# Mixture-of-experts weights split and loaded expert by expert, with tiles gated on their own expert

### What is the reference?

```python
rn = (xf - mu) * rsqrt(var + EPS) * ln_gamma + ln_beta
probs = softmax(rn @ gate_w.T)                  # 8 experts
rw, sel = top_k(probs, 2)
comb = sum(one_hot(sel, 8) * rw[..., None], axis=1)
h = gelu(einsum('nc,efc->enf', xf, w1))         # w1: 8 x 512 x 256
y = einsum('enf,ecf->enc', h, w2)               # w2: 8 x 256 x 512
out = einsum('enc,ne->nc', y, comb)

x = x + 0.5 * moe(layernorm(x))
x = x + attention(layernorm(x))
x = x + 0.5 * moe(layernorm(x))
```

### What does the change do?

In the first MoE the 16 chunks go by expert (w1, w2 in turn), and their loads start when the input has landed. ScalarE makes four high parts and VectorE four low parts within the routing; the other twelve chunks are split in the first twelve tiles, one in each, by ScalarE and VectorE. GpSimd and TensorE make no low parts. Each of the first 14 tiles waits with a value from a table (`need`) for its own expert's weights, the 15th for all. The second MoE loads the weights of two experts at its start and the other six when `moe_xf` has been stored and the sums' start value has been issued. Sixteen tiles of each MoE are written out ahead of the loop instead of four, the parts are stored from the 16th tile on in 1 MB pieces, the identity matrix is made first on GpSimd, and the constant terms of the logits are made behind the last scores instead of ahead of the first.

```diff
 STAGED = 3
+SPLIT_FIRST = 4
+GATED = 14
+WRITTEN_OUT = 16
...
     def pool(self, pool):
         c = Steps(pool, self.const)
+        c.did(pool.memset(self.ident[:], 0.0))
+        c.settle()
+        c.did(pool.affine_select(out=self.ident[:], in_=self.ident[:], compare_op=ALU.not_equal, fill=1.0,
+                                 base=0, pattern=[[-1, P]], channel_multiplier=1))
+        assert c.k == self.IDENT
...
     def vector(self, dve):
+        dve.wait_ge(self.const, self.CLEARED)
+        dve.wait_ge(self.small, 48)
+        for k in range(KC):
+            dve.tensor_scalar(self.gw_gamma[:, k, 0:E], self.gw[:, k, :], self.gamma[:, k:k + 1], None, ALU.mult)\
+               .then_inc(self.beta_ready, 1)
+
+    def vector_rest(self, dve):
         dve.wait_ge(self.const, self.CONSTS)
-        dve.wait_ge(self.small, 48)
...
+        if self.from_kept:
+            for e in range(self.HELD_BACK):
+                self.load_expert(sp, e)
+            for g in range(GROUPS):
+                sp.wait_ge(self.xf_stored[g % len(self.xf)], 16 * (g // len(self.xf) + 1))
+            store_sums()
+            for e in range(self.HELD_BACK, E + 2):
+                sp.wait_ge(self.kept_in[e % 2], 64 * (e // 2))
+                sp.sem_inc(self.expert_in, 1)
+                if e < E:
+                    self.load_expert(sp, e)
+        else:
+            sp.wait_ge(c.x_rows[c.QUARTERS - 1], 16)
+            for n in range(STAGED):
+                self.load_chunk(sp, n)
+            for n in range(STAGED, SPLIT_FIRST + STAGED):
+                sp.wait_ge(self.lo_done, n - STAGED + 1)
+                self.load_chunk(sp, n)
+            store_sums()
+            for n in range(SPLIT_FIRST + STAGED, 2 * E):
+                sp.wait_ge(self.lo_done, n - STAGED + 1)
+                self.load_chunk(sp, n)
             self.keep_weights(sp)
...
+    def load_expert(self, sp, e):
+
+        cut = slice(e * WE, (e + 1) * WE)
+        for p in range(4):
+            sp.dma_start(self.parts[p][:, cut].bitcast(F32), self.kept[p][:, cut]).then_inc(self.kept_in[e % 2], 16)
...
     def load_chunk(self, eng, n):
-        eng.dma_start(self.m.staged[n % STAGED][:], self.chunk(n)).then_inc(self.staged_in[n % STAGED], 16)
...
+        src = self.c.ins[("w1", "w2")[n % 2]]
+        eng.dma_start(self.m.staged[n % STAGED][:], src[:, n // 2 * WE:(n // 2 + 1) * WE])\
+           .then_inc(self.staged_in[n % STAGED], 16)
...
+        for n in range(self.KEPT):
             p, e = n % 4, n // 4
-            cut = slice(e * WE, (e + 1) * WE)
-            sp.wait_ge(self.y_done, 2 * n + 1)
+            cut = slice(2 * e * WE, 2 * (e + 1) * WE)
+            sp.wait_ge(self.y_done, 3 * n + WRITTEN_OUT)
             sp.dma_start(self.kept[p][:, cut], self.parts[p][:, cut].bitcast(F32)).then_inc(self.kept_out, 16)
...
+    def high_part(self, act, n):
+
+        m, (w, cut) = self.m, self.there(n)
+        act.wait_ge(self.staged_in[n % STAGED], 16 * (n // STAGED + 1))
+        act.activation(w[0][:, cut], m.staged[n % STAGED][:], ACT.Copy).then_inc(self.hi_done, 1)
+
+    def low_part(self, dve, n):
+
+        m, (w, cut) = self.m, self.there(n)
+        dve.wait_ge(self.hi_done, n + 1)
+        dve.tensor_tensor(w[1][:, cut], m.staged[n % STAGED][:], w[0][:, cut].bitcast(F32), ALU.subtract)\
+           .then_inc(self.lo_done, 1)
...
-        for g in range(2):
+        normalise(0)
+        if not self.from_kept:
+            self.high_part(act, 0)
+            self.high_part(act, 1)
+        else:
+            normalise(1)
+        weigh()
+        if not self.from_kept:
+            for n in range(2, SPLIT_FIRST):
+                self.high_part(act, n)
+                normalise(n - 1)
+        for g in range(2 if self.from_kept else SPLIT_FIRST - 1, GROUPS):
             normalise(g)
...
-        if not self.from_kept:
-            low_parts(range(done, self.BY_POOL))
...
+            elif not self.from_kept:
+                c.vector_rest(dve)
         shift(c.QUARTERS - 1)
...
         dve.sem_inc(self.shifted, 1)
+        if not self.from_kept:
+            for n in range(2):
+                self.low_part(dve, n)
         dve.wait_ge(self.ex_ready, 1)
...
         dve.tensor_tensor(m.logits[:], m.logits[:], m.eq[:], ALU.add).then_inc(self.comb_ready, 1)
+        if not self.from_kept:
+            for n in range(2, SPLIT_FIRST):
+                self.low_part(dve, n)
         dve.wait_ge(self.ranked, 1)
...
+        if self.from_kept:
+            do(dve.tensor_scalar(m.need[:], m.wsel[:, 0:GATED], float(E + 1), None, ALU.add))
+        else:
+            do(dve.tensor_scalar(m.need[:], m.wsel[:, 0:GATED], 2.0, float(2 * E + 2), ALU.mult, ALU.add))
...
+            if g == GROUPS:
+                fixed()
             if g >= 3:
                 by_token(g - 3)
...
-        if not self.from_kept:
-            pe.wait_ge(self.minus_ready, 1)
-            for n in range(self.BY_POOL, self.BY_POOL + self.BEFORE_RANKS):
-                low_part(n)
         pe.wait_ge(self.chosen_ready, 1)
...
-        if not self.from_kept:
-            for n in range(self.BY_POOL + self.BEFORE_RANKS, 2 * self.NCH):
-                low_part(n)
-            pe.wait_ge(self.lo_left, 2 * self.NCH - self.BY_POOL)
...
-        self.wait_weights(pe)
         pe.wait_ge(self.ids_ready, 1)
...
-        for j in range(-1, 4):
+        for j in range(-1, WRITTEN_OUT):
             body(0, j, (j >= 0, j >= 1, True, j >= 2))
-        with eng.Fori(0, (NS - 5) // ROUND) as n:
+        with eng.Fori((WRITTEN_OUT - 4) // ROUND, (NS - 5) // ROUND) as n:
...
                 off = pe.value_load(m.woff[0:1, bass.ds(j, 1)], min_val=0, max_val=(E - 1) * WE)
+                ready, last = (self.expert_in, E) if self.from_kept else (self.lo_done, 2 * E)
+                if isinstance(j, int) and j < GATED:
+                    pe.wait_ge(ready, pe.value_load(m.need[0:1, j:j + 1], min_val=1, max_val=last))
+                elif isinstance(j, int) and j == GATED:
+                    pe.wait_ge(ready, last)
                 pe.wait_ge(self.xt_lo, j + 1)
...
                 act.activation(m.ht[o][0][:], tb[o][:], ACT.Copy).then_inc(self.ht_hi, 1)
+            if not self.from_kept and isinstance(j, int) and j + 1 + SPLIT_FIRST < 2 * E:
+                self.high_part(act, j + 1 + SPLIT_FIRST)
...
                    .then_inc(self.y_ready, 1)
+            if not self.from_kept and isinstance(j, int) and 0 <= j < 2 * E - SPLIT_FIRST:
+                self.low_part(dve, j + SPLIT_FIRST)
```

More of the change, by code:

```diff
@@ L47 @@
 STAGED = 3
+SPLIT_FIRST = 4
+GATED = 14
+WRITTEN_OUT = 16
+assert (WRITTEN_OUT - 4) % ROUND == 0
 class Steps:
@@ L127, in __init__ @@
         self.waited = sem("waited")
-    CONSTS = 14
+    CONSTS, IDENT, CLEARED = 14, 2, 3
     def sync(self, sp):
@@ L141, in pool @@
         c = Steps(pool, self.const)
+        c.did(pool.memset(self.ident[:], 0.0))
[3 more added lines that the diff above has]
+        assert c.k == self.IDENT
+        c.did(pool.memset(self.gw_gamma[:], 0.0))
+        assert c.k == self.CLEARED
         c.did(pool.memset(self.minus_half[:], -0.5))
-        c.did(pool.memset(self.ident[:], 0.0))
         c.did(pool.memset(self.before[:], 1.0))
@@ L147, in pool @@
         c.did(pool.memset(self.ones_f[:], 1.0))
-        c.did(pool.memset(self.gw_gamma[:], 0.0))
         c.did(pool.memset(self.fresh[:], 1.0))
@@ L157, in pool @@
         c.settle()
-        c.did(pool.affine_select(out=self.ident[:], in_=self.ident[:], compare_op=ALU.not_equal, fill=1.0,
-                                 base=0, pattern=[[-1, P]], channel_multiplier=1))
         c.did(pool.affine_select(out=self.before[:], in_=self.before[:], compare_op=ALU.is_gt, fill=0.0,
@@ L171, in vector @@
                               ALU.mult, ALU.add).then_inc(self.beta_ready, 1)
-        for k in range(KC):
-            dve.tensor_scalar(self.gw_gamma[:, k, 0:E], self.gw[:, k, :], self.gamma[:, k:k + 1], None, ALU.mult)\
-               .then_inc(self.beta_ready, 1)
         dve.tensor_scalar(self.at_zero[:], self.token[:], 0.0, 0.25, ALU.is_equal, ALU.mult).then_inc(self.beta_ready, 1)
@@ L193, in __init__ @@
         self.ids = sb("ids", [P, NS], I32)
+        self.need = sb("need", [P, GATED], I32)
         self.landed = sb("landed", [P, NS + 1], I32)
@@ L208, in __init__ @@
             self.by_expert = [sb(f"by_expert{i}", [P, 2 * P], F32) for i in range(2)]
-            self.minus = sb("minus_ident", [P, P], F32R)
             self.fixed = sb("fixed", [P, 2, E], F32)
@@ L250 @@
 class Moe:
[L257 to L263, removed]
+    KEPT = 2 * E
+    HELD_BACK = 2
     def __init__(self, core, mem, tag, sums, kept, from_kept):
@@ L268, in __init__ @@
         self.kept, self.from_kept = kept, from_kept
+        assert WE == KC * GT * P
         self.parts = [*mem.w1, *mem.w2]
@@ L280, in __init__ @@
         if from_kept:
-            self.kept_in = sem("kept_in")
```

(86 more changed lines are left out.)

### What does the profiler show before the change?

How to read it: one execution, slowest core, us unless ns; L and a number is a source line. 1 busy time by engine, 2 the same in 40 slices (tenths; PEclk the granted TensorE clock), 3 DMA queues, 4 the chain that set the end, 5 groups by cost and what they waited for, 6 DMA issues and landing times.

```text
span 1441.7 us, 30310 instructions
## 1 busy us (share of the span) xinstructions
PE 1234.3 (86%) x8740; PEld 996.6 (69%) x8741; DVE 882.2 (61%) x2258; ACT 744.1 (52%) x1895; POOL 699.4 (49%) x599
## 2 busy tenths in 40 slices
PE   5449999999459999989999999999978059999997
PEld 4238888888346767767676776767666048888887
DVE  6564444444438777777878777787765644444443
ACT  4853333333246667666666666666653443333332
POOL 7215666776214343434434353443443026777775
PEclk9769999999679999999999999999999569999999
DMA  7755666665472606143160614316005954444444
GB/s 246 221 154 119 143 145 145 144 146 114 107 176 54 150 1 155 36 106 83 44 146 0 162 27 101 88 44 131 1 1 201 397 145 74 75 75 74 73 74 59
DMA packets 99973, 159.88 MB, mean 111 GB/s; under 512 B 17808, under 2 KB 61584, under 8 KB 97872
## 3 DMA queue, kind: packets, MB, share of 16 engines
q1 hardware_dynamic: 55024, 110.67, 27.1%
q0 software_dynamic: 27264, 37.82, 16.5%
q10 hardware_dynamic: 17632, 10.75, 2.5%
HBM read 80.55 MB, written 78.66 MB: 110 GB/s over the span
## 4 chain that ended last, share of the span: by engine, by line
PE 64%; DVE 12%; ACT 9%; issue 7%; DMA 5%; SPq 1%; POOL 1%; POOLq 0%; ACTq 0%; DVEq 0%
PE psum L75 15%; PE psum L77 13%; PE psum L76 13%; PE psum L1492 7%; ACT p_rows L1296 5%; DVE negmax L1387 5%; PE psum L1504 4%; PE psum L842 4%; PE psum L1431 3%; PE psum L836 2%; DMA moe_xf<-xt_xf_hot 2%; PE psum L1439 2%; DVE p_rows L1320 1%; DVE xt_xf_hot L701 1%; ACT xt_xf_hot L439 1%
## 5 line engine op out<-in xcount | busy, mean ns | idle before, releaser
L1320 POOL TENSOR_SCALAR p_rows<-p_rows,factor 128x128 f32<-128x128 f32 (+3 forms) x256 | 273.4, 1086 | 413.2 <-DVE factor L1396 413.2
L1296 ACT ACTIVATE p_rows<-psum,negmax 128x512 f32<-128x512 f32 (+3 forms) x512 | 263.3, 534 | 126.0 <-DVE negmax L1387 126.0
L866 ACT ACTIVATE h<-psum 128x512 f32<-128x512 f32 x142 | 84.8, 597 | 326.2 <-PE psum L77 326.2
L1387 DVE TENSOR_REDUCE negmax<-psum 128x1 f32<-128x512 f32 (+3 forms) x512 | 209.4, 481 | 50.9 <-PE psum L1439 50.9
L892 DVE TENSOR_TENSOR xt_lo<-psum,xt_hi 128x256 fp32r<-128x256 f32 x142 | 60.3, 425 | 254.0 <-ACT xt_hi L870 250.5
L535 POOL DMA_INDIRECT xg<-moe_xf,ids x142 | 140.2, 987 | 150.0 <-DVE ids L707 93.8
L1492 PE MATMUL psum<-ident,p_rows 128*128 128x128 f32 x1280 | 165.7, 278 | 25.9 <-ACT p_rows L1296 22.8
L1492 PEld LDWEIGHTS psum<-ident,p_rows 128*128 128x128 f32 x1280 | 146.9, 143 | 42.7 <-ACT p_rows L1296 22.4
L75 PE MATMUL psum<-w_hi,ht_lo 128*128 x568 | 171.1, 301 | 0.5 <-issue 0.2
L76 PE MATMUL psum<-w_lo,ht_hi 128*128 x568 | 158.6, 279 | 0.0
L77 PE MATMUL psum<-w_hi,ht_hi 128*128 x568 | 158.5, 279 | 0.0
(11 more groups left out here) (184 smaller groups left out, 2652.8 us busy)
## 6 DMA issues: line engine op xcount, KB each, us to landing
q_rows<-q_rows_d SPq DMA_DIRECT2D x64, 192.0 KB, 5.4
k_rows<-k_rows_d SPq DMA_DIRECT2D x64, 192.0 KB, 6.0
q_rows_d<-xn_or_qk SPq DMA_DIRECT2D x45, 256.0 KB
kept_w_hi<-w_hi SPq DMA_DIRECT2D x16, 512.0 KB
kept_w_lo<-w_lo SPq DMA_DIRECT2D x16, 512.0 KB
w_hi<-kept_w_hi SPq DMA_DIRECT2D x8, 1024.0 KB, 20.6
w_lo<-kept_w_lo SPq DMA_DIRECT2D x8, 1024.0 KB, 22.9
k_rows_d<-qk_hi SPq DMA_DIRECT2D x30, 256.0 KB
```

The source lines that it names most:

```text
L866: act.activation(m.h[p][:], hb[p][:], ACT.Gelu).then_inc(self.gelu_done, 1)
L1296: last = act.activation(m.rows_of(h)[:, IN_ROWS[i]:IN_ROWS[i] + (i + 1) * P], s[:, AT_QUERY[i]:AT_QUERY[i] + (i + 1) * P], ACT.Exp, bias=m ...
L1320: last = eng.tensor_scalar(m.rows_of(h)[:, cut], m.rows_of(h)[:, cut], m.factor[h % 2][:, i:i + 1], None, ALU.mult)
L1387: dve.tensor_reduce(m.negmax[:, i, h % GH:h % GH + 1], s[:, AT_QUERY[i]:AT_QUERY[i] + (i + 1) * P], AX.X, ALU.max, negate=True).then_inc(s ...
```

### How long did it take before?

| | us |
|---|---|
| median of three runs | 1444.5 |
| lowest, highest | 1443.39, 1446.55 |
| profiled execution, its own time | 1443.46 |
| its span | 1441.7 |

### Did it help?

New time over old: 0.9929, so faster.

| | us |
|---|---|
| changed kernel, median of seven runs | 1434.86 (1431.43 to 1438.58) |
| kernel before, median of seven runs | 1445.49 (1442.85 to 1448.61) |
| ratio | 0.9929, 95% interval 0.9912 to 0.9947 |
| profiled execution, span | 1433.7 |

The account below looks back on a forecast made before the run. Both routings were taken to bound the kernel, through VectorE's serial chain, with the tile loops then at TensorE's pace. The terms -13 - 8 - 10 + 3 = -28 gave 1416.5 us, range 1405 to 1430.

Parts of the forecast that it names:

- 13 from the routing of the first MoE: First MoE, logits to first one-hot: 39.9 us becomes about 27, 13 us saved, with some 3.5 us of added parts.
- 8 ahead of its logits: First MoE before the logits: without ScalarE's 6.1 us stand and with input loaded ahead of weights, 8 us saved.
- 10 in the second MoE: Second MoE: VectorE's 11.15 us wait for the store of moe_xf almost vanishes with fewer weights in front, 10 us saved.
- 3 given back: Twelve tiles carrying splits: gates, late handoffs and gathers amid weight traffic may take 3 us.
- VectorE's chain alone sets when the tiles start: Both routings: VectorE's serial chain sets the tiles' start, TensorE's pace rules afterwards, so whatever is saved should reach the end.
- the splits have room: Twelve split tiles: TensorE is busy 56.3 of 60 us, ScalarE 23.0 and VectorE 24.8, so splits fit.
- The strongest way to a slower kernel: Splits expose some 2.3 us in each of twelve tiles, routing saves only 25 us: 1457 us; chance of slower 0.06.
- Its other half: In the slower-kernel case, gathers and gates add 10 us.

### Why was the prediction wrong?

The forecast was 28 us faster (13 from the routing of the first MoE, 8 ahead of its logits, 10 in the second MoE, 3 given back); measured are 10.6 us (1445.5 to 1434.9). The gain in VectorE's and TensorE's own work was there and larger than forecast. The main cause of the miss is three parts of the change that took it back: a 4 MB copy amid stores that VectorE then waits for in the first MoE, a gate whose value TensorE's queue has to load, and larger stores in the first tile loop. With these three undone at once the kernel took 1419.8 us instead of 1434.9.

Here is the account in the profiled executions. The first MoE's tiles start 14.6 us sooner. From the end of the attention to the first tile of the second MoE it takes 11.3 us less. The loops take 14.7 us longer, counted between the starts of VectorE's operation that scales a tile's result, one per tile; all times of tiles below are counted so. That leaves 11.2 us, of which the spans show 8.0 (1441.7 to 1433.7). Of the rest, 1.5 us lie in the first tile of the second MoE (below), and 1.7 between the first loop and the end of the attention, which the change does not touch; these are not assigned.

**The routing of the first MoE: the work shrank by more than forecast, and the wait behind it was left out.** The logits came 12.2 us earlier (26.11 instead of 38.27 us), where 8 had been expected, and the stretch from the logits to the end of the ranks took 25.9 us instead of 39.9, where 27 had been expected. That is 26 us where 21 had been forecast (13 and 8; of the 8, the rows of the kernel before showed 6.1), but the first tile started only 14.6 us earlier (TensorE's first transpose of a fetched tile at 83.52 instead of 98.14). The failing step is the assumption that VectorE's chain alone sets when the tiles start, so that whatever it saves reaches the end. The one-hot tiles need the memory from which moe_xf is stored; before the change those stores were done when VectorE arrived, and now VectorE, being early, waits 11.63 us for them. The change itself also put 4 MB between them, the start value of the sums, issued at 42.46 us in the middle of the stores. With these 4 MB moved behind the stores the wait fell to 5.55 us, the first tile started 5.8 us earlier, and the kernel took 1427.5 us. The remaining 5.55 us were not forecast either; in that run ScalarE's chain of normalise and store, with landings of 3 to 7 us, runs up to the one-hot tiles.

The rows also agree with what the Trainium skill says in "DMA: Bandwidth & Descriptors", section "Issuing engines are not separate DMA queues": transfers issued from different engines run on the same 16 DMA engines and interleave. Here the store of moe_xf is issued by ScalarE and the 4 MB by SyncE, and the wait for the store was 11.63 us with the 4 MB amid it and 5.55 us with them behind it.

**The second MoE before its tiles: right.** The wait of 11.15 us for moe_xf vanished; from TensorE's first transposes of that MoE to its first fetched tile the time is 10.4 us shorter (62.7 instead of 73.1), 10 was forecast. From the end of the attention it is 11.3 us shorter, since the constant terms of the logits (0.9 us) no longer stand in front. The 4 MB of the sums stand behind the stores there. The first fetched tile itself then took 1.5 us longer: its `y` came 14.5 us after TensorE's first transposes, in the kernel before 13.0.

```profile
1157.68 0.66 PE L810 MATMUL psum<-ident,xg 128*128 128x128 f32 x2 [7.54 <-issue]
```

```profile
1172.37 0.66 PE L836 MATMUL psum<-ident,xg 128*128 128x128 f32 x2 [6.75 <-DMA xg<-moe_xf,ids]
```

TensorE had been idle for 7.5 and 6.8 us, and its granted clock stood at 0.50, the lower of its two levels (1.2 GHz). In the changed kernel it rose about 10 us after those transposes, in the kernel before about 5 us after them (clock, third figure from the end; changed kernel first):

```profile
1167.00:1168.00 1.00, 1.00 (x6) 0.70 (x4) 0.23 (x1) 0.73 (x2) 0.47 (x1) 0.50 1.02 397
1168.00:1169.00 1.00, 0.72 (x4) 0.52 (x4) 0.42 (x2) 0.60 (x1) 0.47 (x1) 0.93 1.04 406
```

```profile
1175.50:1176.50 1.00, 1.00 (x4) 0.81 (x3) 0.00 (x0) 0.00 (x0) 0.00 (x0) 0.50 0.03 8
1177.50:1178.50 1.00, 0.04 (x1) 0.05 (x1) 0.51 (x3) 0.37 (x2) 0.84 (x1) 1.00 0.00 0
```

Why it rose later is not shown.

**The tile loops: 3 us were to be given back, 14.7 were (9.5 in the first, 5.2 in the second).** This term was mis-sized fivefold. The prediction named gates, late handoffs and gathers amid weight traffic for it, but took their price from no row; it worked out only that the splits have room, and that was right.

- The splits cost nothing that shows. With the gates' waits on constants and all splits in place, tiles 0 to 2 and 7 to 10 of the first MoE followed each other at 3.48 us, like tiles with neither split nor gate. From tile 2 to tile 7 they are 3.8 to 4.7 us apart; in the kernel before, without splits, it is 3.6 to 4.6 us there. ScalarE's and VectorE's free time was read rightly, though from a window of the second MoE; the first loop of the kernel before has nearly the same (21.6 and 23.0 us busy of 60).
- The gates do cost. A value loaded from the table `need` into a register of TensorE's queue takes 302 ns, and the register operations behind it 151 and 18 ns. Gated tiles stand 3.9 to 4.1 us apart, the first ungated ones 3.5. With the same waits on constants tiles 5 to 11 went to 3.63 and 3.53 us each; with the value loaded and the wait on a constant they stayed at 3.94 and 3.95. So the load stalls the queue, not the wait. Over tiles 0 to 11 that is 4.8 us in the first MoE and 1.9 in the second, of which later tiles lose a part again: the whole kernel came to 1430.0 us, 4.9 less.
- The stores cost. Between tiles 14 and 62 the first loop lost 6.6 us, with 1 MB pieces, one in three tiles. The same bytes at the same rate in 0.5 MB pieces gave back 5.0 us (kernel: 1429.3 us), the old schedule (0.5 MB, one in two tiles) 6.3 there; the difference of these two is within the scatter of single profiles. The prediction does not mention these stores: the term was put at nothing without a reason.
- In the second loop tiles 1 to 5 took 17.5 us instead of 14.5, and with constants in the gates 18.8, so the gates do not explain it. GpSimd's second scatter-add in the changed kernel waited for the first:

```profile
1181.08 1.59 POOL L530 DMA_INDIRECT out_rows<-y,ids  x1 [4.67 <-DMA out_rows<-y,ids]
...
1185.63 1.59 POOL L530 DMA_INDIRECT out_rows<-y,ids  x1 [1.67 <-DMA out_rows<-y,ids]
```

In the kernel before the same wait is 1.17 us:

```profile
1190.78 1.59 POOL L552 DMA_INDIRECT out_rows<-y,ids  x1 [1.17 <-DMA out_rows<-y,ids]
```

The weights of the held-back experts land in these tiles (212 GB/s in the loop's first 60 us, 65 before). In windows of 4 us the 16 DMA engines are busy all the time until 1181 us, and the scatter-add that waited 4.67 us starts then; the clock is at 1.00 in all of them, so it is not the cause. The changed kernel, then the kernel before over its first tiles:

```profile
1169.50:1173.50 4.00, 3.71 (x26) 3.23 (x25) 1.73 (x7) 1.36 (x3) 0.03 (x1) 1.00 1.03 405
1177.50:1181.50 4.00, 3.83 (x27) 3.29 (x26) 1.60 (x3) 1.36 (x3) 0.42 (x1) 1.00 1.06 370
1185.50:1189.50 4.00, 3.70 (x24) 2.95 (x22) 1.76 (x5) 1.36 (x3) 3.26 (x3) 1.00 0.39 53
```

```profile
1187.00:1191.00 4.00, 4.00 (x30) 3.65 (x29) 1.73 (x5) 1.72 (x5) 2.53 (x3) 1.00 0.42 69
```

That the weights are the cause is argued from these rows; no run moved them.

With constants in the gates, half pieces in the stores and the sums behind the stores of moe_xf, all at once, the kernel took 1419.8 us, 15.1 us less than the changed kernel and 3.3 above the forecast of 1416.5 (24.6 less than the kernel before as measured beside it, where 28 had been forecast). So these three account for most of what was missing. That the time then comes so near the forecast is in part luck: VectorE's routing had been underrated by 5 us, and about as much, 5.6 us, of the wait that had been left out is still there.

**The strongest way to a slower kernel** was to be splits exposed in each of twelve tiles. It did not happen. Its other half, 10 us for gathers and gates, did nearly: tiles 0 to 11 lost 3.6 us in the first loop and 5.1 in the second.

### What carries over to other kernels?

When a serial chain is shortened by tens of microseconds, look for what used to be ready when it arrived: here memory that was still being stored, and the same change had put a 4 MB copy amid those stores. A data-dependent gate on the engine that sets the pace has a price besides any waiting, the load of its value: here 0.3 to 0.5 us in each gated tile; where a constant that is always large enough exists, wait on that. The size of a piece of a background store beside gathers and scatters has a price of its own at an equal rate: here 5.0 us over 48 tiles.

### What did the runs show of the hardware?

- A load of one value into a register of TensorE's queue took 302 ns (median of 28), with 151 and 18 ns of register work behind it. Each tile already had two such loads (142 on each of two lines, medians 303 and 302 ns), at a pitch of 3.5 us; the third one raised the pitch to about 3.95 us. The Trainium skill, "DMA: Bandwidth & Descriptors", section "Latency and other measured facts", gives a floor of about 600 ns for a tensor_load, without saying from which memory; these records, of a table in SBUF, lie at half of that, and the measurement decides.
- The same weight parts stored over the same 48 tiles, in 1 MB and in 0.5 MB pieces: TensorE was busy 174.6 us in 183.8 and 174.7 us in 178.9 beside them, at 161 and 166 GB/s of all transfers.
- A low part of 128x1024 cost VectorE about 1.2 us (2.35 for two), and tiles with one followed each other at 3.48 us, like tiles without.
- In the first tiles of a loop, after TensorE had been idle, the granted clock rose from 0.50 to 1.00 about 5 us after the first transposes in two loops (second loop of the kernel before, first loop with the 4 MB moved) and 9 to 11 us after them in the other 14 (two loops in each of eight kernels). The first `y` came 13.0 and 13.3 us after the transposes in the two, and 14.5 us in the others.
